# Attention loop of a fused adaLN block: both score units of a slot issued ahead of the values

## What was changed

In each slot of a body the two units' scores are issued one behind the other in front of the values, and the single wait ahead of them is for both exponentials of the slot before. Nothing else is changed.

```diff
                 for m in range(GROUPS):
                     if w.main:
-                        pe.wait_ge(b_exp, first + 2 * m + 1)
+                        pe.wait_ge(b_exp, first + 2 * m + 2)
                         scores(first + 2 * m + 2)
+                        scores(first + 2 * m + 3)
                     if w.main or w.b == BODIES:
                         for g in PV_AT[m]:
                             values(GROUPS * w.b + g)
-                    if w.main:
-                        pe.wait_ge(b_exp, first + 2 * m + 2)
-                        scores(first + 2 * m + 3)
                     beside(w, m)
```

## The program it belongs to

```python
# x: (4, 1024, 256); h = layernorm(x) * (1 + ca) + sa
qkv = h @ qkv_w.T + qkv_b                 # 16 heads of 16
q, k = rotate(q), rotate(k)
q = q / max(norm(q), EPS); k = k / max(norm(k), EPS)
scores = einsum('bhqd,bhkd->bhqk', q, k) * HD ** -0.5
attn = softmax(scores)
out = einsum('bhqk,bhkd->bhqd', attn, v)
x = x + ga * (out @ out_w.T + out_b)
# then: h = layernorm(x) * (1 + cb) + sb, routing to 2 of 8 experts,
# silu(h @ w1) * (h @ w3) @ w2, weighted, gated by gb, added to x
```

## Baseline

| | us |
|---|---|
| median of 3 runs | 1588.72 (1584.02 to 1589.69) |
| the profiled execution | 1585.26, its span 1583.0 |
| TensorE matmuls busy | 1341.3 (85%) |
| VectorE busy | 1007.3 (64%) |
| ScalarE busy | 981.6 (62%) |
| GpSimd busy | 592.8 (37%) |
| exponentials, first to last start | 145.4 to 759.9 |

### Profiler output for the unedited kernel

One profiled execution on the slowest core, in us unless ns is written; L12 is line 12 of the kernel. 1 busy time (PEld: TensorE's weight loads), 2 busy tenths in 40 slices (PEclk: granted clock), 3 DMA queues, 4 the chain that ended last, 5 costly groups with the idle time before them and its releaser, 6 DMA issues. The chain is left out here.

```text
span 1583.0 us, 32059 instructions
## 1 busy us (share of the span) xinstructions
PE 1341.3 (85%) x12332; PEld 886.9 (56%) x12332; DVE 1007.3 (64%) x1825; ACT 981.6 (62%) x1127; POOL 592.8 (37%) x625
## 2 busy tenths in 40 slices
PE   5545999999999999999732599999999999999950
PEld 2222333344444443433321488888888888888840
DVE  3555555666666665322449578777777778787738
ACT  1224888777777777999202466667666666667632
POOL 0002555677777776121324322323232222323124
PEclk9677999999999999999755799999999999999985
DMA  4000000000000000000116375766666575657536
GB/s 146 11 10 7 8 8 8 15 28 25 28 28 28 28 22 22 22 25 28 53 49 232 115 251 200 243 221 234 230 217 241 206 255 195 250 212 234 171 112 226
DMA packets 108676, 183.79 MB, mean 116 GB/s; under 512 B 7716, under 2 KB 82468, under 8 KB 108584
## 3 DMA queue, kind: packets, MB, share of 16 engines
q1 hardware_dynamic: 101096, 162.06, 29.4%
q0 software_dynamic: 7488, 20.46, 4.1%
HBM read 159.66 MB, written 22.83 MB: 115 GB/s over the span
## 5 line engine op out<-in xcount | busy, mean ns | idle before, releaser
L327 ACT ACTIVATE EX<-psS 128x1024 f32<-128x1024 f32 x512 | 501.8, 1025 | 121.3 <-PE psS L644 110.6
L1275 PE MATMUL psG<-xh,wh 128*128 128x256 f16 x1248 | 341.0, 273 | 3.7 <-issue 2.3
L1275 PE MATMUL psG<-xh,wl 128*128 128x256 f16 x1248 | 341.0, 273 | 0.0
L1275 PE MATMUL psG<-xl,wh 128*128 128x256 f16 x1248 | 340.9, 273 | 0.0
L672 PE MATMUL psO<-EX,V 128*17 128x256 f32 x4096 | 272.6, 384 | 0.0
L1156 DVE SCALAR_TENSOR_TENSOR wl<-wf,wh 128x2048 f16<-128x2048 f32 x117 | 266.8, 2281 | 0.0
L948 ACT ACTIVATE wh<-wf 128x2048 f16<-128x2048 f32 x117 | 223.6, 1912 | 0.0
L644 PE MATMUL psS<-QT,KT 64*128 64x512 f16 x1024 | 194.2, 388 | 15.9 <-issue 10.0
L969 ACT ACTIVATE sg<-psG 128x512 f32<-128x512 f32 x156 | 93.2, 597 | 175.4 <-PE psG L1275 175.4
L1259 PE MATMUL psY<-wh,hh 128*128 128x256 f16 x624 | 170.2, 273 | 3.0 <-issue 3.0
L1259 PE MATMUL psY<-wl,hh 128*128 128x256 f16 x624 | 170.1, 273 | 0.0
(11 more groups left out here) (191 smaller groups left out, 1878.1 us busy)
## 6 DMA issues: line engine op xcount, KB each, us to landing
wf<-w SPq DMA_DIRECT2D x117, 1024.0 KB, 8.2
wf<-ys_dram SPq DMA_DIRECT2D x16, 512.0 KB, 5.9
xA<-x SPq DMA_DIRECT2D x32, 128.0 KB, 2.1
xC<-x SPq DMA_DIRECT2D x32, 128.0 KB, 2.2
x_dram<-x SPq DMA_DIRECT2D x32, 128.0 KB, 1.7
h_dram<-h SPq DMA_DIRECT2D x32, 128.0 KB, 1.7
X<-x_dram SPq DMA_DIRECT2D x1, 4096.0 KB, 14.8
y<-X SPq DMA_DIRECT2D x8, 512.0 KB, 3.4
```

Source lines behind the costliest of these rows:

```text
L327: nc.scalar.activation(EX[:, n % EXN, :], psS[n % 2][:].rearrange("p h q -> p (h q)"), ACT.Exp, scale=SCALE).then_inc(b_exp, 1)
L1275: mm = nc.tensor.matmul(psG[p % 2][:, g, n, :], (wh, wl)[a][:, u, n, k * F + f * P:k * F + (f + 1) * P], (xh, xl)[b][:, u, k, :], start=(k ...
```

## Forecast, written ahead of the run

TensorE was taken to set the middle bodies, ScalarE nearly the last ones, and the joint wait to put a 2.47 us floor under each slot. 1588.7 us plus 85 (50 and 35) gave 1674 us, range 1645 to 1700.

## Measured

New time over old: 1.0335, so slower.

| | median us | runs |
|---|---|---|
| before | 1586.37 | 1583.82 to 1589.69 (4) |
| changed | 1639.76 | 1638.58 to 1641.05 (4) |

The ratio is 1.0335, 95% interval 1.0309 to 1.0362: 53 us slower. The forecast was 1674 us, 1645 to 1700.

The account below looks back on a forecast made before the run.

Parts of the forecast that it names:

- The mechanism: In the attention loop, both scores wait until both exponentials have ended, so ScalarE idles until the next first scores; 85 us more.
- both terms of the sum: In the attention loop: 50 us added in 24 bodies and 35 us in the last eight.
- The floor of a slot: Attention loop: no slot shorter than release 0.07, scores to exponential 0.43, exponentials 0.95 and 1.02, together 2.47 us.
- That TensorE can't run ahead of the floor: Attention loop: TensorE has its work while ScalarE idles, but cannot run ahead of the 2.47 us slot.
- slot 3 is spared: Middle bodies: only slots shorter than 2.47 us are raised; the long one of about 4.4 us is not.
- The first 24 bodies: Attention loop: TensorE sets middle bodies; raising short slots to 2.47 us adds about 2.0 us a body, 50 us in 24.
- The last eight bodies: End of the attention loop: slots of 1.9 us become 2.47, 0.55 us times 64 slots, 35 us.
- The two other ways: Attention loop: added idling absorbed, about 1587 us (within half a per cent: 0.03); or granted clock falls, slower still, no chance given.
- The expert stage: The stage after the attention loop: untouched by the change, no time added.

## Looking back

### Why the prediction was right in its direction and wrong in its size

The forecast was 85 us more, all of it in the attention loop: 50 us in its first 24 bodies and 35 us in the last eight. Measured are 53 us (1586.4 to 1639.8), of which 50 us lie in the loop: 28 in the first 24 bodies and 22 in the last eight. The mechanism held; both terms of the sum were too large.

**The main cause.** The kernel has two PSUM tiles for scores. Before, one was refilled while ScalarE worked on the other. Now both refills wait until both exponentials have ended, so ScalarE stops once in every slot, from the end of the second exponential to the end of the next scores. The trace of the changed kernel shows it as 0.49 us idle or more before each pair of exponentials (1.94 us), and as waits of 170.3 us for scores where there were 110.6 us. The attention loop grew by 50 us of the measured 53. With this wait alone put into the kernel before, the order left as it was, the kernel took 1726.1 us and its slots 2.82 us. With the order changed and the two waits kept apart it took 1599.7 us against 1585.0, so about 40 of the 53 us go to the joint wait in the new order, and about 15 us (10.6 of them in the loop) to the second scores standing ahead of the values.

The Trainium skill, in "Perfetto Trace Analysis", Optimization Strategy, says that one gap that repeats on an engine can mean that there are too few buffers for the next tile. The trace shows such a gap: 0.49 us of ScalarE's time in 196 of the 256 slots. Its cause is another one here: the number of tiles is unchanged, and it is the wait that makes two tiles act as one.

**The floor of a slot.** The forecast was 2.47 us, from release to scores 0.07, scores to exponential 0.43, then 0.95 and 1.02 us. Measured: 2.43 us, with 0.05 for the release and 1.94 for the pair. This step held; it was 0.04 us high.

**That TensorE can't run ahead of the floor, and that slot 3 is spared.** Held: slot 3 is 4.20 us in the middle bodies (4.30 before), and the short slots 4, 5 and 7 went from 1.96, 2.17 and 1.59 us to 2.42 or 2.43.

**The first 24 bodies.** This is the step that failed. The forecast took it that TensorE sets these bodies, raised each short slot to the floor and left the long ones as they were, slot 6 at 3.0 us. That gave 2.0 us a body and 50 us. Measured are 1.14 us a body in the first eight and 1.09 in the middle sixteen, with the bodies at the edges 28 us in all. Slot 6 was not long by TensorE's work. It ended when VectorE's chain of casts and the split of q and k had come far enough, and that chain runs over slots 4 to 6. While slots 4 and 5 were short, slot 6 waited; when the change stretched them, slot 6 shrank from 3.05 to 2.55 us in the middle bodies (3.21 to 2.43 in the first eight). TensorE's waits for VectorE's cast ahead of the transposes fell from 16.7 us to 3.5, and those for the copy ahead of the router's matmul from 7.7 to 2.8.

With most of the split's subtraction left out of the kernel before, slot 6 fell to 2.43 us and the kernel to 1566.4 us, with TensorE and ScalarE doing all their work. The same cut in the changed kernel left its bodies as long as they were, and the kernel took 1633.3 us. With VectorE's work cut in this way the change costs 67 us, and 45 us of them in the first 24 bodies: 17 of the 22 us by which this term was too large are what VectorE's hold on slot 6 gave back. Putting one group of transposes a slot later, in the kernel before, gained nothing (1595.4 us): TensorE then waited 0.99 us for VectorE's next result.

Part of the hold could be seen before the change, as TensorE's wait of 0.29 us for VectorE's cast ahead of the transposes of slot 6; over the kernel such waits came to 16.7 us.

A smaller part of the same step is that slots set by TensorE became shorter: two units of scores issued together take 0.54 us (405.85 to 406.39 in the timeline of the changed kernel), issued apart 0.32 us each. That is the 0.10 us by which slot 3 fell.

**The last eight bodies.** The mechanism was right and this term was mis-sized: 35 us were forecast, 22 measured. The forecast took their pace, 1.9 us a slot, from a window of 20 us with 21 exponentials. That counts every exponential that the window touches; 20 start in it. It also lies over the end of the loop, where the last body takes 15.60 us and not 16.61, and has slots 5 to 7 of a body, shorter on average than the rest, twice. A body of the steady part took 16.61 us, 2.08 a slot, and went to 19.57 us: 2.96 us more, where 0.55 us a slot had given 4.4.

**The two other ways.** That the added waits would be absorbed because TensorE alone sets every slot, and the time stay at 1587 us, was given little weight and did not happen; what was absorbed is the share in slot 6. That the granted clock might fall in the loop did not happen either: it is 1.00 in the stretch from 740 to 760 us with TensorE busy for 15.89 us, where it had been 1.00 with 19.11, and it stays there from 153 to 819 us.

**The expert stage.** The forecast had it untouched. In the profiles it took 752.6 us after the change and 748.4 before, and 3.4 of these 4.2 us stand behind stretches in which the granted clock was at its lower level: 5.9 us under its first matmuls instead of 3.6, and 3.4 us twice more, near 955 and 1573 us. Ahead of these two TensorE had been busy for 8.22 of 10.2 us and 10.75 of 13.1 us. Nothing in the change reaches this stage, and the changed order with VectorE's split shortened has neither of the two later stretches and takes 749.3 us. What brings them on stays open.

### What to carry to other kernels

Two tiles between a producer and a consumer overlap only while each has its own wait; one wait for both makes the slot the sum of production of the first, both consumptions and the release, and here that sum was read off a trace beforehand to 0.04 us (2.47 forecast and 2.43 measured; with the wait alone in the old order 2.81 and 2.82). When slots differ in length, don't add up the rise of the short ones alone: look for a third engine whose chain spans several slots, since a slot that waits for it gives back what its neighbours lose. Take the pace of a stretch from whole periods of the loop, not from a window that cuts through them.

### What the runs showed of the hardware

Scores use 64 of the 128 rows and values 17 columns of the array. One unit of scores between values takes a step of 0.32 us, two units issued back to back 0.54 us instead of 0.64, so parting the two cost about 0.1 us. "TensorEngine Tiling (Array Packing)" of the Trainium skill, Key Properties, says that a change of the tiling mode drains TensorE; the trace is in line with that, though no run here parts the drain from other costs of a lone issue.
